# Theta, phi and g of both images from one projection, and copies by DMA into the score operands

## The edit

Weights of both images stand side by side: `w_proj` is 128x128 with theta of image 0, theta of image 1, phi of image 0, phi of image 1 as its 32-column groups, and `w_g` is 128x64. One matmul for a chunk gives all four; ScalarE writes the whole upper part (`high`, 128x512) and DVE the whole lower part (`low`), both in memory that layer 0 no longer uses at that time. Six DMAs for each chunk copy 32-row groups into `th[0]` and `ph[0]`, and six large ones (32x4096 each) fill `th[1]` and `ph[1]`. All projections and g matmuls come before block 0; g is copied by ScalarE, and its bias is put into the output projection's bias row once, early in layer 0. The ring of exponentials starts in slot 18, so that the seventh exponential is the first to write memory shared with `high` and `low`, and ScalarE waits there for the copies (`near_in`, `far_in`).

```diff
-def project(nc, pe, both, n, bank=None):
-
-    bank = both.proj_bank(n) if bank is None else bank
-    j, cols = columns(n)
-    pe.wait_ge(both.x1_ready, n % CHUNKS + 1 if j == 0 else CHUNKS)
-    nc.tensor.matmul(both.ps[:, bank, :], both.const["w_proj"][:, j, :], both.xb[:, cols],
+def project(nc, pe, both, c):
+
+    pe.wait_ge(both.x1_ready, c + 1)
+    nc.tensor.matmul(both.ps[:, both.proj_bank(c), :], both.const["w_proj"][:], both.xb[:, c * CH:(c + 1) * CH],
                      start=True, stop=True).then_inc(both.proj_mm, 1)
 
 
-def project_g(nc, pe, both, n, i, bank, col):
-
-    j, cols = columns(n)
-    pe.wait_ge(both.x1_ready, n % CHUNKS + 1 if j == 0 else CHUNKS)
-    p0 = cols.start + i * P
-    nc.tensor.matmul(both.ps[:, bank, col + i * CI:col + (i + 1) * CI], both.xb[:, p0:p0 + P],
-                     both.const["w_proj"][:, j, KR:P], start=True, stop=True).then_inc(both.g_mm, 1)
-
-
-def theta_upper(nc, act, both, n):
...
-def phi_upper(nc, act, both, n, rows):
...
-def upper_parts(nc, act, both, n):
...
-def stage(nc, act, both, n, bank=None):
...
-def lower_parts(nc, pool, both, n):
...
+def project_g(nc, pe, both, c, i):
+
+    pe.wait_ge(both.x1_ready, c + 1)
+    p0, col = c * CH + i * P, (c % 2 * 4 + i) * 2 * CI
+    nc.tensor.matmul(both.ps[:, c // 2 % 2, col:col + 2 * CI], both.xb[:, p0:p0 + P],
+                     both.const["w_g"][:], start=True, stop=True).then_inc(both.g_mm, 1)
+
+
+def high_part(nc, act, both, c):
+
+    act.wait_ge(both.proj_mm, c + 1)
+    nc.scalar.activation(both.high[:, c * CH:(c + 1) * CH], both.ps[:, both.proj_bank(c), :],
+                         ACT.Identity, bias=both.const["bias"][:, 0:1]).then_inc(both.high_ready, 1)
+
+
+def low_part(nc, dve, both, c):
+
+    cols = slice(c * CH, (c + 1) * CH)
+    dve.wait_ge(both.high_ready, c + 1)
+    nc.vector.scalar_tensor_tensor(out=both.low[:, cols], in0=both.ps[:, both.proj_bank(c), :],
+                                   scalar=both.const["bias"][:, 0:1], in1=both.high[:, cols].bitcast(F32),
+                                   op0=ALU.add, op1=ALU.subtract).then_inc(both.low_ready, 1)
+
+
+def copies(both, j):
+
+    t, p = slice(j * CI, j * CI + CI), slice((2 + j) * CI, (3 + j) * CI)
+    return [(0, both.th[j], slice(0, CI), t), (0, both.th[j], slice(CI, 2 * CI), t),
+            (0, both.ph[j], slice(0, CI), p), (0, both.ph[j], slice(2 * CI, KR), p),
+            (1, both.th[j], slice(2 * CI, KR), t), (1, both.ph[j], slice(CI, 2 * CI), p)]
+
+
+def copy_near(nc, sp, both, c):
+
+    cols = slice(c * CH, (c + 1) * CH)
+    if c >= COPY_SEMS:
+        sp.wait_ge(both.near_in[c % COPY_SEMS], 6 * 16 * (c // COPY_SEMS))
+    sp.wait_ge(both.high_ready, c + 1)
+    for low, to, rows, source in copies(both, 0):
+        if low:
+            sp.wait_ge(both.low_ready, c + 1)
+        sp.dma_start(to[rows, cols].bitcast(F32), (both.low if low else both.high)[source, cols].bitcast(F32))\
+            .then_inc(both.near_in[c % COPY_SEMS], 16)
+
+
+def near_count(c):
+
+    return 6 * 16 * (c // COPY_SEMS + 1)
 
 
...
+        LOW_AFTER = (1, 3, 5, 7, 10, 12)
...
+            for c in range(CHUNKS - 2):
+                copy_near(nc, sp, both, c)
...
+            dve.wait_ge(both.w_out_mm, 1)
+            nc.vector.tensor_tensor(both.const["w_out"][KR:KR + 1, 0:C], ps[KR:KR + 1, 2, 0:C],
+                                    both.const["w_out"][KR:KR + 1, 0:C], ALU.add).then_inc(both.w_out_ready, 1)
...
+                    if u == QUARTERS - 1 and i in LOW_AFTER:
+                        dve.wait_ge(kv_free, len(KV))
+                        low_part(nc, dve, both, LOW_AFTER.index(i))
...
-                    for c in range(2):
-                        upper_parts(nc, act, both, c)
-                        stage(nc, act, both, c)
-                    for c in range(2, 6):
-                        upper_parts(nc, act, both, c)
+                    for c in range(6):
+                        high_part(nc, act, both, c)
                     finish_x1(6)
-                    upper_parts(nc, act, both, 6)
-                    stage(nc, act, both, 6)
+                    high_part(nc, act, both, 6)
                     finish_x1(7)
...
-                if n == CHUNKS - 2:
-                    pool.wait_ge(av_free, TAPS * n)
-                    for c in STAGED[:2]:
-                        lower_parts(nc, pool, both, c)
-                    pool.wait_ge(both.phi_lo, 2)
...
+            nc.tensor.matmul(ps[:, 2, 0:C], both.const["g_bias_at"][:], both.const["w_out"][0:CI, 0:C],
+                             start=True, stop=True).then_inc(both.w_out_mm, 1)
...
                     project(nc, pe, both, 2)
                     pe.wait_ge(sub_ready, 2 * QUARTERS)
-                    for c in range(EARLY_G):
-                        for i in range(4):
-                            project_g(nc, pe, both, c, i, c // 4, c % 4 * 4 * CI)
                     project(nc, pe, both, 3)
...
-                    if last and i == 9:
-                        pe.wait_ge(both.staged_ready, 1)
-                        project(nc, pe, both, 4)
-                    if last and i == 13:
-                        pe.wait_ge(both.staged_ready, 2)
-                        project(nc, pe, both, 5)
+                    if last and i in (7, 9):
+                        pe.wait_ge(both.low_ready, 1 + (i == 9))
+                        project(nc, pe, both, 4 + (i == 9))
...
+        FIRST_SLOT = 18
+        LOW_AFTER_SLOT = (7, 15)
...
+            for c in (CHUNKS - 2, CHUNKS - 1):
+                copy_near(nc, sp, both, c)
+            sp.wait_ge(x1_ready, CHUNKS)
+            for low, to, rows, source in copies(both, 1):
+                sp.dma_start(to[rows, :].bitcast(F32), (both.low if low else both.high)[source, :].bitcast(F32))\
+                    .then_inc(far_in, 16)
...
-            for c in (6, 7, 8):
-                lower_parts(nc, pool, both, c)
-            pool.wait_ge(phi_lo, 9)
...
-                    if g >= 1 and projected(g - 1) and d == 0:
-                        pool.wait_ge(six_added, n + 1)
-                        lower_parts(nc, pool, both, projected(g - 1))
-                        pool.wait_ge(phi_lo, projected(g - 1) + 1)
...
+                if c == 2:
+                    pe.wait_ge(low_ready, 4)
+                if c in (4, 6):
+                    pe.wait_ge(gt_ready, c // 2 - 1)
                 for i in range(4):
                     max_slot(4 * c + i)
-                    if c >= EARLY_G:
-                        project_g(nc, pe, both, c, i, c // 4, c % 4 * 4 * CI)
+                    project_g(nc, pe, both, c, i)
                 if c == 0:
-                    pe.wait_ge(phi_lo, 5)
+                    pe.wait_ge(low_ready, 5)
                     project(nc, pe, both, 6)
                 if c == 3:
-                    pe.wait_ge(phi_lo, 6)
                     project(nc, pe, both, 7)
-                    pe.wait_ge(staged_ready, STAGED.index(6) + 1)
-                    project(nc, pe, both, 8)
...
-                    if g_projected(g) and t == AFTER_G:
-                        n = g_projected(g)
-                        free_bank("g", n)
-                        for i in range(4):
-                            project_g(nc, pe, both, n, i, ring_bank("g", n), 0)
-                    if projected(g) and t == AFTER_PROJ:
-                        n = projected(g)
-                        free_bank("proj", n)
-                        project(nc, pe, both, n, ring_bank("proj", n))
...
+            def copy_g(k):
+
+                act.wait_ge(g_mm, 8 * (k + 1))
+                nc.scalar.copy(gt[:, 8 * k:8 * (k + 1), :].rearrange("p a b -> p (a b)"),
+                               ps[:, k % 2, :]).then_inc(gt_ready, 1)
+
+            copy_g(0)
+            copy_g(1)
+            high_part(nc, act, both, 7)
+            copy_g(2)
+            copy_g(3)
...
+                    if g == 0 and t == PRING - FIRST_SLOT:
+                        act.wait_ge(near_in[(CHUNKS - 1) % COPY_SEMS], near_count(CHUNKS - 1))
+                        act.wait_ge(far_in, 6 * 16)
...
-            for c in (2, 3, 4, 5):
-                theta_lower(c, both.proj_bank(c))
-                phi_lower(c, both.proj_bank(c))
-            dve.wait_ge(both.consts1_in, 16 * len(CONSTS1))
...
+                if n in LOW_AFTER_SLOT:
+                    low_part(nc, dve, both, 6 + LOW_AFTER_SLOT.index(n))
```

More of the change, by code:

```diff
@@ L41 @@
 KR = 3 * CI
-STAGE_RING = 4
-STAGED = [0, 1] + list(range(6, 2 * CHUNKS))
 ROWS = 4
-EARLY_G = 2
+COPY_SEMS = 4
 BLOCKS = PER_CORE * CHUNKS
-CONSTS1 = {"w_proj": [P, 2, P], "w_out": [P, C + 1], "ident": [P, P], "bias": [P, 1],
-           "bias_g": [P, 4 * CI]}
+CONSTS1 = {"w_proj": [P, P], "w_g": [P, 2 * CI], "w_out": [P, C + 1], "ident": [P, P], "bias": [P, 1],
+           "g_bias_at": [CI, P]}
 def columns(n):
     return n // CHUNKS, slice(n % CHUNKS * CH, (n % CHUNKS + 1) * CH)
-def project(nc, pe, both, n, bank=None):
```

(112 more changed lines are left out.)

30 lines of the change are left out of this document (removed).

## The computation

```python
def _L1_conv_ref(x, Wg, bg, Wt, bt, Wp, bp, Ww, bw):
    g_x = _proj(x, Wg, bg).transpose(0, 2, 1)          # [pixel, 32]
    theta_x = _proj(x, Wt, bt).transpose(0, 2, 1)      # [pixel, 32]
    phi_x = _proj(x, Wp, bp)                           # [32, pixel]
    f = jnp.einsum('bnd,bdm->bnm', theta_x, phi_x)
    f_div_C = jax.nn.softmax(f, axis=-1)
    y = jnp.einsum('bnm,bmd->bnd', f_div_C, g_x)
    ...
    W_y = jnp.einsum('od,bdhw->bohw', Ww, y) + bw[None, :, None, None]
    return W_y + x
```

## The kernel as it stood

| | before |
|---|---|
| median of 3 runs | 679.02 us |
| lowest, highest | 678.31, 711.07 us |
| profiled execution: its time, its span | 678.63 us, 676.7 us |
| busy share PE, DVE, ACT, POOL | 92%, 73%, 52%, 71% |
| chain that ended last, by engine | PE 70%, DVE 5%, POOL 3%, ACT 2% |
| first score matmul of block 0, last exponential | 213.7, 665.8 us |

### One profiled run, no edit

The page is one execution under the profiler, slowest core; times in us unless marked ns, Lnnn a source line. Parts: engine busy times, 40 slices in busy tenths (PEclk is TensorE's granted clock), DMA queues, the critical chain, the costliest instruction groups (busy, mean ns, idle before and its releaser), DMA issues.

```text
span 676.7 us, 11204 instructions; the slowest of 8 cores (673.3 to 676.7 us)
## 1 busy us (share of the span) xinstructions
PE 621.3 (92%) x4224; PEld 349.5 (52%) x4224; DVE 496.3 (73%) x789; ACT 354.3 (52%) x656; POOL 479.1 (71%) x249
## 2 busy tenths in 40 slices
PE   2899889686498999999999999999999999999996
PEld 1234444455276555655555565555555555555432
DVE  3278888887779777777677777777777787777454
ACT  2131312217152767675766767566665666656663
POOL 5006656384943979898898989899788897898910
PEclk9899979797766999999999999999999999999999
DMA  8031100000000000000000000000000000000000
GB/s 198 13 73 38 37 1 2 1 2 1 0 1 0 1 1 10 0 9 9 1 8 2 8 1 9 9 0 9 1 9 9 1 8 1 9 9 1 8 9 9
DMA packets 4788, 8.80 MB, mean 13 GB/s; under 512 B 1024, under 2 KB 1408, under 8 KB 4736
## 3 DMA queue, kind: packets, MB, share of 16 engines
q1 hardware_dynamic: 3584, 6.97, 4.5%
q10 hardware_dynamic: 1152, 1.13, 0.7%
HBM read 5.99 MB, written 2.10 MB: 12 GB/s over the span
## 4 chain that ended last, share of the span: by engine, by line
PE 70%; DVE 5%; POOL 3%; ACT 2%; issue 2%; POOLq 0%; DVEq 0%; ACTq 0%
PE ps L819 24%; PE ps L873 21%; PE ps L784 18%; POOL acc L486 3%; PE ps L831 2%; DVE tmax L992 2%; PE ps L63 2%; PE ps L72 1%; PE ps L840 1%; PE ps L793 1%; DVE av L378 1%; DVE lsum L350 1%; ACT prob L944 1%; ACT ph L86 0%; PE ps L822 0%
## 5 line engine op out<-in xcount | busy, mean ns | idle before, releaser
L992 DVE TENSOR_REDUCE tmax<-ps 128x1 f32<-128x512 f32 x512 | 317.2, 683 | 105.4 <-PE ps L784 105.3
L944 ACT ACTIVATE prob<-ps 128x512 f32<-128x512 f32 x512 | 263.6, 613 | 115.4 <-PE ps L873 114.9
L784 PE MATMUL ps<-ph,th 96*128 96x512 f32 x512 | 212.2, 418 | 9.5 <-DVE av L378 3.9
L873 PE MATMUL ps<-th,ph 100*128 100x512 f32 x512 | 217.2, 429 | 1.9 <-ACT prob L944 1.6
L740 POOL TENSOR_TENSOR sums<-prob 128x1024 f32<-128x1024 f32 x75 | 178.1, 2375 | 41.5 <-DVE sum_last L1006 30.5
L743 POOL TENSOR_TENSOR sums<-sums,prob 128x1024 f32<-128x1024 f32 x75 | 178.9, 2385 | 20.2 <-ACT prob L944 11.4
L819 PE MATMUL ps<-prob,gt 128*32 128x512 f32 x1024 | 167.1, 598 | 0.0
L873 PEld LDWEIGHTS ps<-th,ph 100*128 100x128 f32 x512 | 96.8, 190 | 97.7 <-issue 65.4
L822 PE MATMUL ps<-sums,ones 128*32 128x512 f32 x256 | 121.7, 598 | 0.0
L784 PEld LDWEIGHTS ps<-ph,th 96*128 96x128 f32 x512 | 100.8, 197 | 32.0 <-issue 8.3
L486 POOL TENSOR_TENSOR acc<-acc,av 128x512 f32<-128x512 f32 x56 | 71.2, 1272 | 12.3 <-DVE av L378 5.0
(11 more groups left out here) (75 smaller groups left out, 472.6 us busy)
## 6 DMA issues: line engine op xcount, KB each, us to landing
xw<-in_x SPq DMA_DIRECT2D x16, 297.0 KB, 4.7
out_dram<-osb SPq DMA_DIRECT2D x16, 128.0 KB, 2.2
headsum_sel<-in_headsum_sel ACTq DMA_DIRECT2D x1, 544.0 KB, 10.3
weights<-in_weights ACTq DMA_DIRECT2D x1, 256.0 KB, 2.7
w_proj<-in_w_proj ACTq DMA_DIRECT2D x1, 128.0 KB, 10.0
ident<-in_ident ACTq DMA_DIRECT2D x1, 64.0 KB, 11.7
bias_g<-in_bias_g ACTq DMA_DIRECT2D x1, 64.0 KB, 12.0
w_out<-in_w_out ACTq DMA_DIRECT2D x1, 32.5 KB, 11.0
```

What stands on the lines that cost most here:

```text
L784: nc.tensor.matmul(ps[:, ring_bank("slot", n), :], th[j][0:KR, q0:q0 + P], ph[j][0:KR, (k // 4) * CH:(k // 4 + 1) * CH], start=True, stop= ...
L873: nc.tensor.matmul(ps[:, n % SCORE_BANKS, :], ph[j][0:KR + ROWS, t * P:(t + 1) * P], th[j][0:KR + ROWS, cols], start=True, stop=True).then ...
L944: nc.scalar.activation(prob[:, prob_slot(g, t), :], ps[:, (MT * g + t) % SCORE_BANKS, :], ACT.Exp).then_inc(exp_done, 1)
L992: nc.vector.tensor_reduce(tmax[:, m % 2, k % 4, k // 4:k // 4 + 1], ps[:, ring_bank("slot", n), :], AX_X, ALU.max).then_inc(max_free, 1)
```

## Forecast, written ahead of the run

The prediction took TensorE to bound the kernel from block 0 on, and a chain through GpSimd and then DVE between the layers. 679.0 - 12.8 (blocks) - 7.7 (before block 0) = 658.5 us, range 652 to 668.

## Timing with the edit

The edit saved 3.1% of the run time.

| | before | after |
|---|---|---|
| median | 678.93 us (4 runs) | 657.14 us (4 runs, 655.13 to 659.16) |
| ratio, 95% interval | | 0.9685, 0.9666 to 0.9704 |
| span of the profiled execution | 676.7 us | 654.9 us |
| busy share PE, DVE, ACT, POOL | 92%, 73%, 52%, 71% | 92%, 75%, 49%, 69% |
| first maximum matmul, median of 8 cores | 176.4 us | 173.6 us |

The last two rows split the gain: about 10.7 us lie before block 0, and 11.9 us in the blocks. One of the four runs before was slow, 711.07 us, and the ratio leaves it out.

A forecast was written before the change was run, and what follows sets the result against it.

The forecast's parts named there:

- The blocks: Blocks 0 to 7: projections and g matmuls done once for both images, before block 0, remove 7 x 0.86 + 8 x 0.85 = 12.8 us.
- the work of ScalarE, GpSimd and DVE there costs nothing: In the blocks: the removed work of ScalarE and GpSimd is off the chain of waits and brings nothing.
- GpSimd resumes 7 us earlier: Between the layers: without ScalarE's staging and its own two lower halves, GpSimd resumes additions near 159 instead of 165.94 us.
- Maximum matmuls from 184.15 to 174.5 us: Before block 0: six low parts, mostly under GpSimd's additions, replace DVE's eight lower parts; maximum matmuls start about 9.5 us earlier.
- From there to block 0, 31.5 us instead of 29.6: Maximum matmuls to block 0: eight more g matmuls at the low clock, one projection less, about 2 us more than 29.6.
- the term of 7.7 us: Before block 0: the gain from block 0 starting near 206 us instead of 213.7.
- Far copies end near 204 us, just in time: Six 0.5 MB copies start near 190 us, take 14 us at 224 GB/s, end just before block 0's seventh exponential needs them.
- the mild form of the way to the other side: Block 0: slower copies between partitions cause some microseconds of waiting, the range's upper end; the strongest form gives 679 us.
- The sum: Whole kernel: 679.0 - 12.8 - 7.7 = 658.5 us.

## Looking back

### Why the prediction was right, and where its terms were off

The main cause of the outcome is in the blocks: the bounding engine's projections and g matmuls are done once for two images and no longer once for each. With those matmuls of TensorE alone put back, to no use, the kernel took 667.8 us instead of 656.4 (678 before), and the stretch from first to last exponential was as long as before, 451.3 us against 451.1, where the changed kernel takes 439.2. The rest of the gain lies before block 0.

**The blocks: forecast -12.8 us, measured -11.9.** The step was that TensorE bounds the blocks, so that projection (0.86 us) and g matmuls (0.85 us) fall off the span one for one. In the run just told the period of a block went from 27.83 to 29.56 us. That the work of ScalarE, GpSimd and DVE there costs nothing held too: put back alone, with operations of the same kind and length, the kernel took 656.5 us. The term came out 0.9 us short. In block 0 the large copies hold the seventh exponential for up to 1.8 us, which the term left out; with the same copies cut in two that wait was gone, and first to last exponential took 437.7 us, 13.4 less than before. So the wait is large enough to explain the 0.9, though no run took it away and left all else alone.

**GpSimd resumes 7 us earlier: held as a step, mis-sized.** The profiled cores, the slowest of each kernel, show 165.9 and 159.2 us, but they start this part 1.9 us apart. Counted from GpSimd's first addition for chunk 5, which all cores can be compared by, it took up chunk 6 after 21.2 us instead of 26.0: 4.8 us earlier. With its four operations put back there it resumed 4.2 us later, and the first exponential came 4.0 us later. So GpSimd's place on the chain was right, and a microsecond of it is worth nearly a microsecond.

**Maximum matmuls from 184.15 to 174.5 us, 9.65 sooner: the time held (172.85 us in the profiled execution), the reading did not.** The 184.15 us of before were not the first maximum matmul but the fourth, which DVE's lower parts held; the first was at 178.3. By the same count as above the first moved by 3.5 us and the fourth by 8.0.

**From there to block 0, 31.5 us instead of 29.6: this step failed.** It added 2 us for more g matmuls "at the low clock". From the fourth maximum matmul to the first exponential the kernel took 30.3 us before and 26.9 after: 3.4 us less, not 2 more. The low clock was no property of the stretch. Before, TensorE idled for DVE's eight operations, and on the slowest core its granted clock was 0.50 from 180 to 192 us and 0.57 to 198; after, it had work from 173 us on and was granted 1.00 from 180 to 198 on all cores. With DVE's eight operations put back there, 5.9 us in all, the first exponential came 8.9 us later, and the clock was 0.50 again. The 3 us above the work itself agree with what the rows of that run give for the slower clock, 3.6 us. The Trainium skill, page TensorE: Matmul & The Clock Gate, "HAM oscillation — how this bites in real kernels", describes the same course: an engine that waits falls back to the slow clock, and the next work starts at it. This case's granted clocks agree: 0.50 after the wait, 1.00 where there was none. In all, the term of 7.7 us should have been 10.7, or 11.4 by the count from chunk 5. Put back one at a time, GpSimd's work and DVE's make 4.0 and 8.9 us, more than that together; what the new work there costs on the other side was not isolated.

**Far copies end near 204 us, just in time: mis-sized.** They began at 190.6 us as forecast but landed at 207.8: 17 us instead of 14. The rate was nearly right. From 190.6 to 204 us the queue moved 213 GB/s with its engines busy 98% of the time, where 224 were forecast. What the term left out is the end: from 204 to 208 us the engines were 49% busy and moved 107 GB/s. ScalarE waited 1.8 us on the slowest core. The price was more than the wait: two cores then ran for about 7 us at 1.2 GHz and were some 3 us longer than the other six, and the kernel's time is its slowest core's. In another run of the same kernel it was one core, after a wait of 2.0 us. Cores of other runs waited 1.8 to 2.1 us and kept the full clock, so what decides between them is open. The forecast had named such a wait as the mild form of the way to the other side.

**The sum.** 658.5 us against 657.14. Three us too little gained before block 0 and, the other way, 0.9 us too much in the blocks; and the kernel's time, that of its slowest core, fell by 21.8 us where the two stretches fell by 22.6 on the median core. The sum is closer than its terms, and that part of it is luck.

### What to carry to other kernels

Where one engine is busy all of a stretch, count what it has to issue there: that term came back nearly one for one, 12.1 of 12.8 us, and work of the others put beside it cost nothing until one operation of DVE grew from 0.28 to 2.08 us, which made the kernel 3.7 us longer. Before block 0 the rule is another: there two engines were nearly level (0.68 us for a reduction of DVE, 0.85 us for a pair of matmuls at the low clock), and an idle stretch of TensorE was paid twice, by itself and by the lower clock after it. A copy that leaves the chain's engines free still has a place in a queue; here moving half of the large copies ahead of small ones took away one wait of 2 us and made another of 5. And the cores reach the same point of the program up to 3 us apart, so a shift of a few us is read from an event that all of them share and not from one core's clock time.

### What the runs showed of the hardware that was not expected

DVE operations with both operands in SBUF took longer beside GpSimd's operations: 32x512 took 1.65 us beside its additions and 0.74 when they were over; 128x128 took 2.08 us among GpSimd's operations of 2.4 us, and 0.28 with one operand in PSUM. The Trainium skill, page SBUF — State Buffer, "SBUF: two separate sides", says that such an operation of DVE and one of GpSimd exclude each other for their whole length. The durations agree. The changed kernel's lower parts read one operand from PSUM and took 0.75 us.

Issuing a copy is not always cheap: the first two large ones took SyncE 0.59 us each, the third 1.5 us, and the last three 2.2 to 2.5 us, while the queue's engines were full. That the full queue is the reason is not shown.
